# A mixture-of-experts tail on one core: the gather of block b+6 ahead of the scatter of block b

## The edit

An iteration issues the gather one block further ahead, and iteration 0 has one too; gathers 0 to 5 stay ahead of the loop. The last gather, that of block 23, goes from iteration 18 to iteration 17. In the list of GpSimd the gather of block b+6 stood right behind scatter b; it now stands ahead of mark b-2 and scatter b. The counts are the same: 24 gathers, 24 scatters.

```diff
             for b in range(NB):
                 if b == NF:
                     pool.wait_ge(s_tab, 4)
-                if 0 < b < NB - NF:
-                    gather(b + NF)
+                if b + NF + 1 < NB:
+                    gather(b + NF + 1)
                 if 2 <= b < NB - 2:
                     tell_filled(b - 2)
                 scatter(b)
```

## The computation

```python
h = concat([patches @ W_tok + b_tok, (weight_l @ weight_r)[x_txt]], axis=1)
h = h + gated_linear_attention(layernorm(h))          # 16 heads, scan over 68 tokens
x = layernorm(h)
probs = softmax(x @ Wg); top_vals, top_idx = top_k(probs, 2); top_vals /= sum(top_vals)
y_e = relu(x @ W1[e] + b1[e]) @ W2[e] + b2[e]         # for the two chosen experts e of a token
out = h + sum over the two e of top_val_e * y_e
```

## The kernel as it stood

| what | us |
|---|---|
| median of 3 runs | 343.54 (342.97 to 344.21) |
| profiled execution, its own time | 342.33 |
| its span | 340.6 |
| time outside the span | 1.7 |
| TensorE busy | 315.3 |
| GpSimd busy | 159.6 |

### Its profile

How to read it: one execution, slowest core, us unless ns; L and a number is a source line. 1 busy time by engine, 2 the same in 40 slices (tenths; PEclk the granted TensorE clock), 3 DMA queues, 4 the chain that set the end, 5 groups by cost and what they waited for, 6 DMA issues and landing times.

```text
span 340.6 us, 7975 instructions
## 1 busy us (share of the span) xinstructions
PE 315.3 (93%) x2795; PEld 292.8 (86%) x2796; DVE 198.9 (58%) x421; ACT 141.7 (42%) x325; POOL 159.6 (47%) x228
## 2 busy tenths in 40 slices
PE   7888999999999999999999999999979797979980
PEld 7667998999999999999998888888879797979970
DVE  2057288658668684868888225887834353434326
ACT  1158653362243535233325244322725543545440
POOL 4990226133231611333302995758456565556662
PEclk9999999999999999999999999999999999999997
DMA  6981007023002060000000004118657576767468
GB/s 174 294 283 48 2 2 239 11 70 132 2 16 94 2 233 0 2 2 2 1 3 2 0 2 140 64 30 273 201 167 226 182 197 204 204 179 229 128 204 270
DMA packets 18470, 38.45 MB, mean 113 GB/s; under 512 B 2753, under 2 KB 9922, under 8 KB 18306
## 3 DMA queue, kind: packets, MB, share of 16 engines
q1 hardware_dynamic: 16002, 31.43, 30.4%
q0 software_dynamic: 2432, 6.56, 6.0%
HBM read 32.60 MB, written 5.37 MB: 112 GB/s over the span
## 4 chain that ended last, share of the span: by engine, by line
PE 72%; DVE 9%; issue 7%; DMA 3%; another core or an unknown queue 3%; ACT 2%; SPq 1%; ACTq 0%; POOL 0%; DVEq 0%; POOLq 0%
PE ps L779 8%; PE ps L517 8%; PE ps L691 8%; PE ps L707 7%; PE ps L951 7%; PE ps L519 7%; PE ps L518 7%; PE ps L671 3%; PE ps L673 3%; PE ps L672 2%; PE ps L531 2%; PE ps L966 2%; DMA pt<-patches 2%; PE ps L964 2%
## 5 line engine op out<-in xcount | busy, mean ns | idle before, releaser
L1397 DVE RECIPROCAL invU<-U 128x272 f32<-128x272 f32 x32 | 57.8, 1829 | 0.0
L517 PE MATMUL ps<-xnhi,wlo 128*128 128x272 f32 x192 | 57.6, 300 | 0.0
L1816 POOL TENSOR_TENSOR qA<-qraw,invU 128x544 f32<-128x544 f32 x16 | 22.5, 1404 | 72.8 <-DVE invU L1397 37.9
L519 PE MATMUL ps<-xnhi,whi 128*128 128x272 f32 x192 | 55.3, 288 | 0.0
L518 PE MATMUL ps<-xnlo,whi 128*128 128x272 f32 x192 | 55.3, 288 | 0.0
L951 PE MATMUL ps<-xt,w 128*128 128x128 f32 x384 | 47.5, 277 | 6.4 <-DVE xt L1673 5.8
L951 PEld LDWEIGHTS ps<-xt,w 128*128 128x128 f32 x384 | 44.9, 191 | 7.9 <-DVE xt L1673 6.3
L1404 DVE TENSOR_TENSOR pb<-ps,causal 128x592 uint32<-128x592 uint32 (+3 forms) x32 | 27.4, 856 | 25.7 <-PE ps L691 25.5
L1931 POOL DMA_INDIRECT yrows<-yb,scatter_u x24 | 26.7, 1111 | 27.2 <-DVE yb L1690 15.2
L517 PEld LDWEIGHTS ps<-xnhi,wlo 128*128 128x128 f32 x192 | 36.1, 188 | 0.8
L779 PE MATMUL ps<-wo,oT 128*128 128x264 f32 x144 | 36.6, 394 | 0.0
(11 more groups left out here) (235 smaller groups left out, 651.7 us busy)
## 6 DMA issues: line engine op xcount, KB each, us to landing
w<-w SPq DMA_DIRECT2D x32, 512.0 KB, 5.3
wraw<-w_attn SPq DMA_DIRECT2D x8, 384.5 KB, 3.6
yin<-yrows SPq DMA_DIRECT2D x8, 256.0 KB, 4.4
pt<-patches SPq DMA_DIRECT2D x5, 288.0 KB, 6.3
wv<-w_v SPq DMA_DIRECT2D x4, 256.0 KB, 3.2
oT<-w_ot SPq DMA_DIRECT2D x1, 1024.0 KB, 10.7
wo<-w_o SPq DMA_DIRECT2D x2, 512.0 KB, 12.1
b<-b SPq DMA_DIRECT2D x1, 1024.0 KB, 4.8
```

The costliest lines, as they stand in the source:

```text
L517: pe.matmul(dst, slo, mhi[n], start=(i == 0), stop=False)
L519: last = pe.matmul(dst, shi, mhi[n], start=False, stop=(i == len(pairs) - 1))
L1397: dve.reciprocal(invU[:, g * GT:(g + 1) * GT], U[:, g * GT:(g + 1) * GT]).then_inc(s_a, 1)
```

## Expected

TensorE, busy for 93% of the span, bounds the kernel; only its idle time can be won. 6.1 us won less 2.3 us for new short trains is 3.8 us less: 339.7 us, 8 in 10 from 337.2 to 345.2.

## On the chip

The kernel now needs 1.2% less time.

The changed kernel takes 340.58 us (median of 18 runs), the kernel before 343.97 us (18 runs beside them). The ratio is 0.9883, with a 95% interval from 0.9853 to 0.9912: 1.2% faster, or 343.97 x 0.0117 = 4.0 us (3.0 to 5.1). Its profiled execution took 339.69 us, with a span of 337.9. The forecast was 339.7 us.

The account below looks back on a forecast made before the run.

Parts of the forecast that it names:

- The loss, 6.1 us: Expert stage: three long TensorE steps lose 5.73 us and the last train 0.38 us, 6.1 us to be won.
- The cause, trains on GpSimd: Expert stage: close runs of GpSimd DMAs hold TensorE's signals; 1.9 us if a gather closes one, 0.38 if a scatter.
- the rival beside it: Second rival: trains are the hold's result or form as before, so nothing changes, 343.5 us; chance 0.22.
- The mechanism, the waiting gather: GpSimd's loop: the moved gather waits for the held turn, so trains close with a scatter; signals at 287.5 instead of 288.9.
- 0.72 was written: Expert stage: held signals come 0.72 us after the end of the scatter that closes a train.
- the earlier rows, put at 0: GpSimd's loop: gathers issued a step earlier gain 0, as only gather 5's landing shows in the chain of waits.
- What remains, 2.3 us: Expert stage after the change: new short trains still cost 2.3 us.
- six trains of three at 0.38 us: Expert stage, steps 4 to 20: one short train every three steps, 6 x 0.38 = 2.3 us.
- the third rival: Expert stage: gather and scatter behind it hold signals every step, 0.47 us each, 1.9 us slower, 345.4 us; chance 0.20.
- the range of this case: Whole kernel, likeliest case (chance 0.38): 338.5 to 341.2 us, for three to nine short trains.
- First train and end, 0 each: Five DMAs from 245.83 on keep their length (-1.3 to +1.3 us, taken as 0); the end from 319.36 only shifts.
- The first rival, no trains left: Expert stage: a 0.6 us gap ends all holds, all 6.1 us come back, 337.4 us; chance 0.17.

Follow-up runs that it names:

- e3: Kernel before with a 128x256 memset on GpSimd behind every gather and scatter of the loop: 335.43 us beside 342.54, ratio 0.9828.
- e5: Kernel before with a tiny 128x1 memset on GpSimd behind every gather and scatter of the loop: 343.73 us, ratio 1.0035.
- e1: Kernel before, order kept, but from gather 6 on each gather waits for one turn more: 338.4 us, ratio 0.9875.
- e2: Changed order with six row buffers instead of three, so gathers come early without waiting; against the kernel before: 345.02 us, ratio 1.0008.
- e6: Kernel before with the 128x256 memset on GpSimd behind the loop's scatters alone: 337.3 us, ratio 0.9887.
- e7: Kernel before with the 128x256 memset on GpSimd behind the loop's gathers alone: 343.85 us, ratio 0.9981.
- e11: Changed kernel with the 128x256 memset on GpSimd behind its gathers alone: 339.87 us, ratio 0.9895 against the kernel before.
- e4: Changed kernel with the 128x256 memset behind every gather and scatter of the loop: 336.84 us, ratio 0.9831 against the kernel before.
- e8: Kernel before plus 16 unread scatters, four back to back at each of four head pairs in the attention stage: 343.16 us, ratio 1.0074.

## Review

### Why the prediction was right

**The loss, 6.1 us.** The 17 steps took 65.6 us before and 59.0 when all DMAs were spaced: 6.6 us. The 0.5 us that I had left out lie in the steps behind the long ones: `up` takes 2.05 us there instead of 1.95, and such a step 273.02 - 269.49 = 3.53 us; one more, from 280.41 to 284.01, takes 3.60.

**The cause, trains on GpSimd.** I had it from a coincidence in time and said so. It is shown now for this stage by e3 and e5: 0.48 us between the DMAs ends the holds, 0.30 us with an instruction between them doesn't. ScalarE's remote waits, 16.0 us, vanish in e3. The Trainium skill (SBUF — State Buffer, Who interferes with whom) has it that DMA never contends with a compute engine and that PE and ACT wait on no one; that is a rule on ports, and what came late here was a signal, so it did not decide, and the rival beside it fell.

**The mechanism, the waiting gather.** The gather waits for the held turn, the train ends with a scatter, and the copy goes on at 268.38, which is 268.38 - (266.59 + 1.03) = 0.76 us behind it, where 0.72 was written. e1 shows that this wait is all of the gain, e2 that the earlier rows, put at 0, are worth 0, both to within half a per cent.

**What remains, 2.3 us.** Measured: 62.6 - 59.0 = 3.6 us, less the 1.05 us of the lower clock: 2.6. That 2.3 comes so near is luck: the sum fits, its form doesn't. I had six trains of three at 0.38 us; there are two, at 3.93 - 3.44 = 0.49 and 4.20 - 3.44 = 0.76 us, and eight close pairs of gather and scatter at 0.1 to 0.4 us a step. The pairs are the third rival's pattern, which I had given 0.47 us in each step. Its price was too high because I let the signal come 0.72 us behind the scatter's end; behind the scatter of 270.46 it comes 272.02 - (270.46 + 1.41) = 0.15 us after. By 1.47 us per DMA the pair is through at 269.11 + 2.94 = 272.05. In the range of this case, nine short trains give 343.5 - 6.1 + 9 x 0.38 = 340.8 us and not 341.2.

**First train and end, 0 each.** `up` of the first step behind it starts at 253.51 instead of 253.75, 0.24 us earlier. From the last step on it is 337.9 - 316.15 = 21.75 us instead of 340.6 - 319.36 = 21.24. So the span's difference is - 0.24 - 2.97 + 0.51 = - 2.7 us. Without the 1.05 us of clock in `up` it would be 3.75, where the forecast had 3.8, and the ratio says 4.0. The terms meet so closely in part because the loss (0.5 us more than written) and what remains (0.3 more) err to opposite sides.

**The first rival, no trains left.** This is not what the change does, but e3 does it: 335.43 us beside 342.54. I had priced it at 6.1 us; the ratio of e3 gives 342.54 x 0.0172 = 5.9.

### What to carry to other kernels

When two engines wait long for "remote" at once, lay the timeline of the engine that issues indirect DMAs beside them and look at the gaps between these DMAs; here trains of four DMAs 0.30 us apart cost up to 1.95 us a step, single pairs as close 0 to 0.4 us, and 0.48 us everywhere cost nothing. A wait that happens to open such a gap can be worth more than the earlier issue for which an instruction was moved, and an idle instruction on a half-idle engine can do the same if it is long enough (0.32 us here; 0.12 and 0.22 were not). Try which gaps of the loop have to open: in the kernel before, those behind the scatters were enough in the one trace of it (e6, 17 steps in 58.7 us), those behind the gathers were not in either order (e7, e11), and both kinds did it in both (e3, e4).

### What the runs showed of the hardware

- GpSimd's indirect DMAs have rows of mostly 1.03 to 1.04 us, but in the expert stage TensorE's signals behave as if each took some 1.47 us (1.46 to 1.50 in five trains and a pair) and the next were queued behind it. The scatters of e8 in the attention stage don't bear this out. By what path the signals are held no trace here shows.
- In the chain of waits of the changed kernel, the transfer of a gather takes longer than its row on GpSimd (245.15, 1.28 us), as for the earlier trace rows:

```profile
245.15 4.51 DMA xg<-xrows,gather_u
```

  The Trainium skill (Perfetto Trace Analysis, DMA Instruction — SWDGE (GPSIMD)) says that such a row ends when the last descriptor is written and not when the data has moved; this trace agrees, 1.28 us against 4.51.
- More work can be faster and a little more can be slower: memsets of 0.32 us behind each DMA gave 0.9828, of 0.22 us 1.014, of 0.12 us 1.0035, which isn't told from no change.
